# Graph attention on one core: adjacency tiles transposed by DMA in the main loop

### Which function is being tuned?

```python
h = jnp.maximum(_layernorm(x, axis=-1), 0.0)
h = (h @ W).reshape(n, HEADS, OUT_DIM)
e_src = jnp.einsum('nhd,hd->nh', h, a_src)
e_dst = jnp.einsum('nhd,hd->nh', h, a_dst)
scores = jax.nn.leaky_relu(e_src[:, None, :] + e_dst[None, :, :], negative_slope=0.2)
scores = jnp.where((adj > 0)[:, :, None], scores, -jnp.inf)
alpha = jax.nn.softmax(scores, axis=1)
out = x + jnp.einsum('ijh,jhd->ihd', alpha, h).reshape(n, HEADS * OUT_DIM)
```

### Which lines change?

In blocks 0 to 6, SyncE issues one transposing DMA for each tile, from `nat` to `adjT`, ahead of the load of the next raw tile; the two transfers are counted on `turned`. TensorE's transposes and VectorE's shifts leave the main loop. VectorE writes 0xF8 into `nat` where it wrote 0x7C and shifted later. The preparation of block 0 stays as it was.

```diff
+        turned = [sem("turned0"), sem("turned1")]
...
                         if prep:
 
                             hold(sp, nat_rdy, n * 2 + (NT + s + 3))
+
+                            hold(sp, plus_rdy, n * BT + 1)
+                            m2 = n + NT // 2
+                            sp.dma_start_transpose(
+                                adjT[:, (m2 // (NT // 2)) % 2, (m2 % (NT // 2)) * 2 + s, :].bitcast(u16).rearrange(
+                                    "p (i r) -> p i r", i=IT),
+                                nat[:, s, :, :].rearrange("p i j -> p (i j)").bitcast(u16)).then_inc(turned[s], 16)
                             load_raw((n + (NT // 2 + 1)) % (NI * NT // 2), s)
...
+            def convert_next(n, s):
+
+                dve.wait_ge(raw_ld[s], n * 32 + (NT // 2 + 1) * 32)
+                dve.wait_ge(turned[s], n * 16 + 16 * (s + 1))
+                dve.tensor_scalar(nat[:, s, :, :], raw[:, s, :, :], 0.0, float(0xF8), ALU.is_gt,
+                                  ALU.mult).then_inc(nat_rdy, 1)
+
...
             project(NT // 2 - 1, True)
+            store_T(NT // 2 - 1, 1)
...
                         if tt == BT - 1:
-                            dve.wait_ge(adjT_rdy, ib * NT + (NT + 2))
+                            dve.wait_ge(turned[1], ib * (NT // 2 * 16) + 32)
...
                         if prep and q % 2 == 0:
-                            convert(n + NT // 2, q // 2)
-                        if prep and q % 2 == 1:
-
-                            store_T(n + (NT // 2 - 1) + q // 2, 1 - q // 2)
+                            convert_next(n, q // 2)
...
                     hold(dve, s_ld[odd], (g // 2) * 16 + 16)
-                    hold(dve, adjT_rdy, ib * NT + (NT + 1))
+
+                    hold(dve, turned[0], ib * (NT // 2 * 16) + 16)
+                    hold(dve, turned[1], ib * (NT // 2 * 16) + 16)
...
-            with dve.Fori(0, NI - 1) as ib:
-                body(ib, True)
-            store_T(NI * NT // 2 - 1, 1)
-            body(NI - 1, False)
+            dve.wait_ge(adjT_rdy, NT + 2)
+            blocks(dve, body)
...
                         ins.then_inc(steps, 1)
-                        if prep and tt % 4 == 1:
-                            transpose_adj(n + NT // 2, tt // 4)
```

More of the change, by code:

```diff
@@ L285, in _ @@
                 sp.wait_ge(raw_ld[s], 32 * (NI * NT // 2 + 1))
+                sp.wait_ge(turned[s], 16 * ((NI - 1) * NT // 2 + 1 + s))
             sp.wait_ge(s_ld[0], 16 * (NI * H // 2 + 1))
@@ L748, in _ @@
                 pe.sem_inc(s, 16)
+            for s in range(2):
+                pe.sem_inc(turned[s], 16 * (s + 1))
             pe.wait_ge(const_rdy, 7)
```

### What did one profiled run look like?

How to read it: one execution, slowest core, us unless ns; L and a number is a source line. 1 busy time by engine, 2 the same in 40 slices (tenths; PEclk the granted TensorE clock), 3 DMA queues, 4 the chain that set the end, 5 groups by cost and what they waited for, 6 DMA issues and landing times.

```text
span 2274.9 us, 95923 instructions
## 1 busy us (share of the span) xinstructions
PE 2065.9 (91%) x35416; PEld 2038.0 (90%) x35416; DVE 2053.9 (90%) x3451; ACT 1928.0 (85%) x2131; POOL 164.9 (7%) x207
## 2 busy tenths in 40 slices
PE   2770099999999999999999999999999999999998
PEld 1550099999999999999999999999999999999998
DVE  6669699999999999999999999999999999997776
ACT  1553499999999999999999999999999999999996
POOL 0002100000000000000000000000010000000000
PEclk9995599999999999999999999999999999999999
DMA  6874667776776777777677667667777667763332
GB/s 234 283 238 173 221 198 219 230 229 218 227 223 222 219 219 230 223 228 228 218 228 233 217 218 229 221 215 232 224 222 230 227 218 229 221 190 94 94 93 79
DMA packets 371225, 477.35 MB, mean 210 GB/s; under 512 B 19712, under 2 KB 284416, under 8 KB 371200
## 3 DMA queue, kind: packets, MB, share of 16 engines
q1 hardware_dynamic: 365056, 460.28, 63.6%
q0 software_dynamic: 6144, 16.79, 2.5%
HBM read 450.44 MB, written 26.54 MB: 210 GB/s over the span
## 4 chain that ended last, share of the span: by engine, by line
PE 88%; issue 4%; DVE 3%; ACT 3%; DVEq 1%; DMA 0%; POOL 0%; ACTq 0%; SPq 0%; POOLq 0%
PE acc L825 80%; PE tp L760 5%; DVE nat L507 2%; ACT accs L441 2%; PE acc L780 1%; PE acc L767 1%; ACT wslot L402 1%; DVEq L604 0%; DVE minus L483 0%; DVEq L483 0%; DVE raw L620 0%; PE acc L818 0%; ACT raw L402 0%; DMA wslot<-pack 0%; DVE plus L610 0%
## 5 line engine op out<-in xcount | busy, mean ns | idle before, releaser
L825 PE MATMUL acc<-wslot,minus 128*128 128x130 f16 x16384 | 1890.2, 220 | 0.0
L825 PE MATMUL acc<-wslot,plus 128*128 128x130 f16 x16384 | 1875.7, 220 | 0.0
L418 ACT ACTIVATE plus<-srep,hbias 128x1024 int8<-128x1024 f32 x1664 | 1755.6, 1152 | 102.3 <-PE acc L825 90.0
L825 PEld LDWEIGHTS acc<-wslot,plus 128*128 128x128 fp8e5 x16384 | 1475.6, 98 | 0.0
L825 PEld LDWEIGHTS acc<-wslot,minus 128*128 128x128 fp8e5 x16384 | 1475.3, 98 | 0.0
L657 DVE SCALAR_TENSOR_TENSOR plus<-plus,wslot,adjT 128x512 uint32<-128x512 uint32 x1024 | 724.2, 745 | 43.1 <-ACT plus L418 30.2
L665 DVE TENSOR_SCALAR minus<-plus 128x512 uint32<-128x512 uint32 x1024 | 410.9, 426 | 81.8 <-PE acc L825 80.2
L507 DVE TENSOR_SCALAR nat<-raw 128x2048 uint8<-128x2048 int32 x256 | 311.8, 1218 | 0.0
L640 DVE TENSOR_SCALAR plus<-srep,wslot 128x1024 uint8<-128x1024 f32 x384 | 291.5, 759 | 0.0
L513 DVE TENSOR_SCALAR adjT<-tp 128x1024 uint16 (+1 forms) x256 | 176.5, 689 | 19.0 <-issue 6.7
L760 PE MATMUL tp<-identb,nat 128*128 128x128 bf16 x2048 | 156.7, 219 | 26.9 <-DVE nat L507 26.9
(11 more groups left out here) (90 smaller groups left out, 464.9 us busy)
## 6 DMA issues: line engine op xcount, KB each, us to landing
raw<-in_adj_dram SPq DMA_DIRECT2D x516, 512.0 KB, 4.8
wslot<-pack SPq DMA_DIRECT2D x516, 275.0 KB, 3.0
srep<-srow SPq DMA_DIRECT2D x33, 512.0 KB, 4.5
pack<-wslot SPq DMA_DIRECT2D x16, 550.0 KB, 3.0
pack<-raw SPq DMA_DIRECT2D x16, 550.0 KB, 3.4
adjT<-in_x_dram SPq DMA_DIRECT2D x4, 2048.0 KB, 17.7
osb<-in_x_dram POOLq DMA_DIRECT2D x64, 128.0 KB, 4.1
out_dram<-osb POOLq DMA_DIRECT2D x64, 128.0 KB, 2.6
```

The source lines that it names most:

```text
L418: ins = act.activation(cm[:, :, b].bitcast(mybir.dt.int8), srep[:, odd, :], ACT.Identity, bias=hbias[:, odd, r + b:r + b + 1], scale=HUGE)
L825: ins = pe.matmul(group(i), rows, wts[:, 2 * k + b, m, 0:GW], start=False, stop=False, skip_group_check=True)
```

### How long did it take before?

| of the profiled execution | value |
|---|---|
| its own time | 2276.43 us |
| its span | 2274.9 us |
| TensorE matmul busy | 2065.9 us (91%) |
| VectorE busy | 2053.9 us (90%) |
| ScalarE busy | 1928.0 us (85%) |
| GpSimd busy | 164.9 us (7%) |
| moved by DMA | 477.35 MB, 210 GB/s |
| chain that ended last: products L825 | 80% of the span |
| chain that ended last: transposes L760 | 5% of the span |

### What was predicted before the run?

The prediction took TensorE to bound the main loop: 0.78 us x 112 groups = 88 us saved, less 5 us for ScalarE and VectorE as next limits, gives 83 us saved and 2195 us, range 2180 to 2600 us.

### Did it help?

The kernel now needs 4.1% less time.

The kernel takes 2185.1 us (median of four runs, 2183.5 to 2186.4) where it took 2278.7 us: a ratio of 0.9588, 95% interval 0.9572 to 0.9605, or 93.6 us less.

The account below looks back on a forecast made before the run.

Parts of the forecast that it names:

- TensorE sets the pace: Main loop: a preparing group of eight steps takes 15.56 us, with TensorE busy 99%, VectorE 96%, ScalarE 91%.
- the DMA hides: Main loop: two added 256 KB transposing DMAs per group fit the DMA engines' slack; moderate delay is hidden, needed a block later.
- The size, from the last block: Last block already runs without transposes at 14.8 us a group, so 0.78 us x 112 = 88 us may go.
- Five microseconds off for ScalarE and VectorE: Preparing groups: ScalarE at 14.2 and VectorE at 13.5 of 14.8 us are close behind; 5 us taken off, 83 us saved.
- The DMA price: Per preparing group, 512 KB of transposing DMA at 224 GB/s take 2.3 us, with about 3.7 us left.
- counter-case: Main loop: 2048 packets cost 8.1 us, group 19.2 us, DMA bound, kernel near 2690 us; slower by over 0.2%: 0.42.

### Why was the prediction right?

Predicted were 2195 us and a saving of 83 us; measured were 2185.1 us and 93.6 us. The path was forecast rightly: TensorE sets the pace, and the DMA hides. That the DMA would hide was nearly an even bet, 0.52 for faster against 0.42 for slower, because no row of before showed a transposing DMA; to that extent the outcome is luck.

**The main cause.** TensorE sets the pace of the main loop, and each of the 1792 transposes took an issue slot there, the time from one instruction to the next, like any product. With the transposes put back alone, reading a constant and waited for by nobody, the kernel took 2278.2 us, as long as before (ratio 0.9998), though the DMA still did the real transposition and VectorE stayed relieved. The slot is read from the pace: a group of eight steps took 15.58 us for 273.5 TensorE instructions before and 14.75 us for 257.5 after, 57 ns each on average, so 16 transposes are 0.91 us a group by count; 0.83 us were saved, 52 ns for each transpose, and the same 52 ns were lost when they were put back. The 219 ns that the profile gives for one transpose is its time in the pipeline, not its price.

**The size, from the last block: nearly right.** The kernel before already ran a block without transposes, the last one; its heads (four groups each) followed one another by 59.1 us, and from that the forecast took 0.78 us for each of 112 groups, 88 us. The preparing groups now take 14.75 us each, 59.0 us a head, and the trace puts the whole gain in them, 93.1 us, 5 us more than that forecast. A stretch of the same kernel without the work to be removed was a good model, as its ScalarE and TensorE work was the same.

**Five microseconds off for ScalarE and VectorE: not needed.** The forecast took them off the 88 us because these two would be nearly as full as TensorE. ScalarE rose to 864.02 of 900 us, 96%, and VectorE fell to 13.6 us of a group's 14.72, as forecast, but TensorE waited hardly more for either (9.6 us in 1600, 8.7 before). This term is about half of the miss of 10 us; the other half is the 5 us above. The closeness of VectorE was real all the same: with its shifts alone put back, 1.4 us a group, it was 98% busy and the kernel took 2206.5 us, 21.4 us more. So the change needed both halves: TensorE's slots made the gain, and taking the shifts off VectorE kept 21 us of it.

**The DMA price: the direction held, both sizes were off.** The forecast priced the two transposing DMAs of a group at 2.3 us of the DMA engines, by the rate of bytes, where it saw 3.7 us left; its counter-case said 8.1 us, by 2048 packets at 63 ns each, and a time near 2690 us, which lies beyond the 2600 us at which its range ends. The packets were counted nearly rightly (2112 in a group), but a packet added 24 ns of queue time, so 3.2 us a group, inside the 3.7. The DMA engines' share of busy time rose from 0.71 to 0.98, which looks like a limit and was not one: with the transposing DMAs left out it fell to 0.77, and the kernel took 2184.0 us, 1.1 us less, their ranges overlapping. How far the limit is was shown by issuing each transposing DMA twice: 2358.8 us in one run, with late weights that held VectorE and through it TensorE. One more transposing DMA for each tile is thus past the slack, at 174/224 = 0.78 us each on average; that is the price of its issue, its transfer and a slightly lower granted clock of TensorE (0.98 instead of 1.00) together, and the runs do not part them.

The page "Advanced Engine Details and Errata" of the Trainium skill, section "X-Bar Transpose (TRN2)", says that transposing DMAs are as fast as regular ones and expects 350 to 400 GB/s. The trace does not agree for transfers beside other traffic: 256 KiB in 1056 x 24 ns/16 = 1.58 us of queue time is 166 GB/s, where the loop without them moved 237 GB/s at a share of 0.77, or 308. Queue time may count overlapping packets twice (the share reached 1.06 with each transposing DMA issued twice), and no run here shows a transposing DMA alone.

### What carries over to other kernels?

Where an engine sets the pace, a small instruction on it costs its issue slot (here 52 ns, not the 219 ns that its row shows), and the saving from moving it is best read from a stretch of the same kernel that already runs without it. Ask also who stands next: here VectorE at 96% would have taken back 21 of the 94 us had its part of the work stayed. A new transfer on a queue that looks nearly full was free here, although loads behind it came late (VectorE waited 104 us for weights), because the engine that waited for them had slack and the one that sets the pace did not wait. Test that by leaving the transfer out, and the margin by doubling it.

### What did the runs show of the hardware?

- The share of busy DMA engines is no capacity: a stretch read 0.98 with no effect on the time, and 1.06 with each transposing DMA issued twice, above the whole, so some of the time is counted more than once (overlapping packets would do that; it was not looked into).
- A transposing DMA held SyncE's queue for 1260 ns at issue (median of 224), where two loads of `raw` together show 0.97 us in the same kernel's timeline; it landed 3.7 us later (median). The source line's view of the changed kernel:

```profile
L268 SPq DMA_TRANSPOSE adjT<-nat x224: 1244/1260/1489, 286.1 to 1934.0; - x112
...
DMA to landing us min/median/max: 3.0/3.7/5.6
```

- Of two transposing DMAs back to back the second held the queue longer, with a median of 2490 ns against 1261 for the first. The source lines' views of the kernel that issues each twice, the first of a pair, then the second:

```profile
L269 SPq DMA_TRANSPOSE adjT<-nat x224: 1244/1261/1983, 285.5 to 2104.0; - x112
L273 SPq DMA_TRANSPOSE adjT<-nat x224: 1237/2490/4357, 287.3 to 2105.5; - x112
```
